# One fp32 product in place of two for the sums of squares of an expert's weights

**Trace summary.** One profiled execution on the slowest core, in us unless ns is written; L12 is line 12 of the kernel. 1 busy time (PEld: TensorE's weight loads), 2 busy tenths in 40 slices (PEclk: granted clock), 3 DMA queues, 4 the chain that ended last, 5 costly groups with the idle time before them and its releaser, 6 DMA issues.

```text
span 461.3 us, 13037 instructions
## 1 busy us (share of the span) xinstructions
PE 423.9 (92%) x4252; PEld 381.7 (83%) x4252; DVE 307.7 (67%) x539; ACT 289.0 (63%) x609; POOL 305.3 (66%) x457
## 2 busy tenths in 40 slices
PE   7606999999999999999999999999999999989980
PEld 6506988988999988999899999889999899979880
DVE  4799774877667577577577577555566667756650
ACT  6604949878687777787786675444444556655550
POOL 5632853778788878788778887876555666464361
PEclk9955899999999999999999999999999999999995
DMA  8989299456445434232243332342333332011231
GB/s 303 343 240 349 97 342 339 129 156 157 133 67 139 139 59 132 47 62 37 48 120 75 65 54 24 72 70 49 50 51 45 47 50 49 14 26 29 26 36 19
DMA packets 27178, 49.46 MB, mean 107 GB/s; under 512 B 8267, under 2 KB 21645, under 8 KB 24941
## 3 DMA queue, kind: packets, MB, share of 16 engines
q0 software_dynamic: 13632, 18.00, 24.0%
q1 hardware_dynamic: 9280, 30.45, 18.5%
q10 hardware_dynamic: 4205, 0.17, 0.5%
HBM read 40.08 MB, written 17.83 MB: 126 GB/s over the span
## 4 chain that ended last, share of the span: by engine, by line
PE 77%; DVE 7%; ACT 4%; DMA 2%; issue 2%; POOL 1%; another core or an unknown queue 0%; DVEq 0%; SPq 0%; POOLq 0%; ACTq 0%
PE bank L1295 51%; PE y_banks L1376 18%; PE bank L1255 3%; PE bank L1280 3%; DMA stage<-in_weights 2%; ACT area L800 2%; DVE area L1092 1%; PE bank L1164 1%; PE y_banks L1243 1%; DMA out<-area,cto 1%; DVE area L1090 1%; POOL out L638 1%; ACT area L824 1%; DVE stage L1117 1%; ACT w_hi L738 0%
## 5 line engine op out<-in xcount | busy, mean ns | idle before, releaser
L1295 PE MATMUL bank<-area,w_hi 128*128 128x256 f16 x1536 | 253.8, 273 | 0.3 <-issue 0.2
L1295 PE MATMUL bank<-area,w_lo 128*128 128x256 f16 x768 | 209.3, 273 | 0.0
L814 ACT ACTIVATE area<-bank,cprm 128x256 f32<-128x256 f32 (+1 forms) x264 | 131.0, 557 | 55.4 <-PE bank L1295 47.3
L1295 PEld LDWEIGHTS bank<-area,w_hi 128*128 (+1 forms) x1536 | 150.1, 98 | 17.9 <-issue 0.7
L638 POOL DMA_INDIRECT out<-area,cto x71 | 121.6, 1713 | 45.3 <-issue 21.0
L1090 DVE CAST area<-area 128x512 f16<-128x512 f32 (+1 forms) x144 | 68.0, 472 | 118.6 <-ACT area L814 105.7
L1092 DVE TENSOR_TENSOR area<-area 128x512 f16<-128x512 f32 (+1 forms) x144 | 100.8, 700 | 5.0
L603 POOL DMA_INDIRECT area<-x_ext,cfrom x65 | 72.0, 1107 | 37.9 <-POOL cfrom L598 27.9
L1376 PE MATMUL y_banks<-w_hi,area 128*128 (+1 forms) x520 | 90.7, 273 | 2.8 <-DVE area L1092 2.8
L1295 PEld LDWEIGHTS bank<-area,w_lo 128*128 (+1 forms) x768 | 75.1, 98 | 8.7
L824 ACT ACTIVATE area<-area,cw 128x256 f32<-128x256 f32 x71 | 32.2, 499 | 71.4 <-DVE area L1097 50.6
(11 more groups left out here) (205 smaller groups left out, 458.9 us busy)
## 6 DMA issues: line engine op xcount, KB each, us to landing
stage<-in_weights SPq DMA_DIRECT2D x10, 1024.0 KB
area<-in_x SPq DMA_DIRECT2D x8, 512.0 KB, 7.2
x_ext<-in_x SPq DMA_DIRECT2D x8, 512.0 KB
out<-in_x SPq DMA_DIRECT2D x8, 512.0 KB
w_lo<-in_weights SPq DMA_DIRECT2D x4, 1024.0 KB
w_hi<-in_weights SPq DMA_DIRECT2D x2, 1024.0 KB
out<-area,cto POOLq DMA_INDIRECT x71
area<-x_ext,cfrom POOLq DMA_INDIRECT x65
```

Source lines behind the costliest of these rows:

```text
L814: ins = act.activation(to[:, m * T + u * wide:m * T + (u + 1) * wide], ps_h[layer][b][:, a * T + u * wide:a * T + (u + 1) * wide], ACT.Rel ...
L1295: ins = nc.tensor.matmul(banks[m // 2][:, (m % 2) * T:(m % 2) * T + wide], weight, xp[:, cols], start=(k == 0 and n == 0), stop=(k == chun ...
```

**Old kernel.**

| what | value |
|---|---|
| time, median of 3 runs | 464.17 us (463.86 to 465.04) |
| span of the profiled execution (its own time is not listed apart) | 461.3 us |
| TensorE busy with products | 423.9 us (92%) |
| VectorE, ScalarE, GpSimd busy | 307.7, 289.0, 305.3 us |
| share of the chain that ended last | TensorE 77%, VectorE 7%, ScalarE 4% |
| mean granted TensorE clock, 40 to 66 us | 0.82 of full speed |
| the same, from 66 us on | 1.00 of full speed |

**Reference program.**

```python
def reference(x, genre_embed, rms_w, wg_W, wg_b, gg_W, gg_b, W1, b1, W2, b2, W3, b3):
    var = jnp.mean(x * x, axis=-1, keepdims=True)
    xn = rms_w * (x * jax.lax.rsqrt(var + EPS))
    gate_w = jax.nn.softmax(xn @ wg_W + wg_b + (genre_embed @ gg_W + gg_b), axis=-1)
    topk_w, topk_i = jax.lax.top_k(gate_w, 2)
    cw = jnp.sum(jax.nn.one_hot(topk_i, 8) * topk_w[..., None], axis=-2)
    h1 = jax.nn.relu(jnp.einsum('bsh,ehm->bsem', x, W1) + b1)      # 256 -> 512
    h2 = jax.nn.relu(jnp.einsum('bsem,emn->bsen', h1, W2) + b2)    # 512 -> 512
    out_e = jnp.einsum('bsen,enh->bseh', h2, W3) + b3              # 512 -> 256
    return x + jnp.einsum('bseh,bse->bsh', out_e, cw)
```

**Modification.** The two halves of layer two are added by ScalarE, in place, in column 2 of `wsq`, after an expert's last square. TensorE then makes one fp32 product with three columns in place of one with three and a second one with one column that was accumulated onto the third. The semaphore `s_wsq` counts five events for each expert instead of four.

```diff
+SUMS = 5
...
                 if i + RING == PAIRED_AT:
-                    pool.wait_ge(s_wsq, 4 * E)
+                    pool.wait_ge(s_wsq, SUMS * E)
...
             def squares(q):
                 wait_staged(act, q)
+                e = q // 2
                 for a in range(2):
                     n = 2 * q + a
                     if q < 2 * FRONT:
                         junk = unread(n * HALF, HALF)
                     else:
-                        act.wait_ge(s_wsq, n)
+                        act.wait_ge(s_wsq, n + e)
                         junk = unread_late
                     act.activation(junk, staged(q)[:, a * HALF:(a + 1) * HALF], ACT.Square,
-                                   accum_out=wsq[:, q // 2, 2 * (q % 2) + a:2 * (q % 2) + a + 1]).then_inc(s_wsq, 1)
+                                   accum_out=wsq[:, e, 2 * (q % 2) + a:2 * (q % 2) + a + 1]).then_inc(s_wsq, 1)
+                if q % 2:
+                    act.wait_ge(s_wsq, SUMS * (e + 1) - 1)
+                    act.activation(wsq[:, e, 2:3], wsq[:, e, 2:3], ACT.Identity, bias=wsq[:, e, 3:4]).then_inc(s_wsq, 1)
...
             def weight_sums(e):
-                pe.wait_ge(s_wsq, 4 * (e + 1))
+                pe.wait_ge(s_wsq, SUMS * (e + 1))
                 if e == 0:
                     pe.wait_ge(s_part, 1)
                     nc.tensor.matmul(ps_whole, ones32[:, :], part, start=True, stop=True)
                 else:
                     pe.wait_ge(s_wsc, e)
-                nc.tensor.matmul(ps_sums, ones32[:, :], wsq[:, e, 0:3], start=True, stop=False)
-                nc.tensor.matmul(ps_sums[:, 2:3], ones32[:, :], wsq[:, e, 3:4], start=False, stop=True)\
-                  .then_inc(s_sum, 1)
+                nc.tensor.matmul(ps_sums, ones32[:, :], wsq[:, e, 0:3], start=True, stop=True).then_inc(s_sum, 1)
```

**Predicted.** TensorE was taken to bound the kernel from 75 to 260 us. Six products at 0.9 to 1.4 us plus 0.1 us at expert 0 gave 1.0 to 1.5 us; taking 1.1 us gave 463.1 us, range 461.9 to 464.7 us.

**After the run.** Run time stayed within half a per cent, down by 0.4%.

| | before | after |
|---|---|---|
| time, median of 22 runs each | 464.25 us (463.24 to 465.85) | 462.56 us (461.42 to 466.5) |
| ratio, 95% interval | | 0.996 (0.9945 to 0.9975) |
| profiled execution: time, span | not listed, 461.3 us | 462.05 us, 459.7 us |

What follows compares the result with a forecast made beforehand.

Steps and rivals of the forecast that it cites:

- The six products on TensorE's path: At the sums of six of eight experts, one product fewer saves 0.14 to 0.23 us each, 0.9 to 1.4 us together.
- the kept product's own drain: At the sums, some of the hold may be this drain, so 1.1 us was taken from 1.0 to 1.5 us.
- ScalarE's addition is free in the steady stage: For the six experts, the added instruction costs nothing: ScalarE waits on VectorE there, and the sum is needed a step later.
- Expert 0 gains 0.1 us: At expert 0's sums, 0.42 us of product is removed and some 0.3 us of addition with handoff added: net gain 0.1 us.
- The clock as the way to the other side: After expert 0's wait, the clock rises 4 us later: about 2 us lost against 1.1 gained, 465.1 us; no separate chance.
- expert 1's sums: In the first tile's step, whose end is set by VectorE's table building: no gain counted.

**Why the prediction was right in direction and short in size.**

The forecast was 463.1 us, 1.1 us less than before; measured were 462.56 us, 1.7 us less (interval 1.2 to 2.6 us). That is 0.36% faster: the forecast had given more chance to a time within 0.3% of before (0.47) than to a larger gain (0.39). Its mechanism, TensorE's time for the removed products, was right and sized too small. That the time still came within 0.5 us of it is in part luck, as a shorter end of the program was not in its sum and a later start, in the profiled execution, stood against that.

**The six products on TensorE's path: right mechanism, taken too small.** The forecast saw that TensorE sets the time from 75 to 260 us and priced a removed product at 0.14 to 0.23 us, then leaned to the low side, since part of a product's hold (the time for which it keeps TensorE) might be the kept product's own drain. It is not: eight more such products for each of six experts lengthened the steady stage by 10.75 us, 0.224 us each. Six are worth 1.34 us. The stage, from the second tile's third layer to the second paired tile, fell from 309.06 to 307.91 us; a pause of 0.2 us of TensorE near 147 us took some of the gain back. With the change made for all experts but the first, an execution without that pause had 307.70 us, 1.36 us less. The chain of waits had shown the right price, 0.22 us a piece, before the change.

**ScalarE's addition is free in the steady stage: right.** With the addition in place and a second product of one column put back, the stage took 309.07 us against before's 309.06 us.

**Expert 0 gains 0.1 us: right, as far as one execution of each kernel shows.** The forecast set 0.4 us for the product against 0.3 us for the addition. From the end of the last square's read-out to the products that follow the sums, 1.35 us passed before (43.30 to 44.65 us) and 1.25 us after (43.87 to 45.12 us). With expert 0 alone changed the kernel took 464.11 us against 464.15 us, with an interval (0.9 us less to 0.6 us more) too wide to show 0.1 us.

**The clock as the way to the other side: it did not happen.** The forecast's strongest rival was that the later start at expert 0 delays the clock's rise by 4 us and costs 2 us. The granted clock rose from the 1.2 to the 2.4 GHz level at 49.2 us before and at 50.0 us after, 5.9 and 5.8 us behind TensorE's wait for the squares (the forecast had read some 4 us, too short already for the kernel before), and so no later in the work by that measure. The stretch from the landing of expert 0's weights to the second tile's third layer was 0.07 us longer after, so the 0.1 us there did not last. This stretch holds expert 1's sums too, for which the forecast counted nothing.

**The end of the program: missed.** The forecast treated everything behind the sums as carried along. In the profiled executions the stretch from the second paired tile to the end fell from 74.47 to 73.39 us, with no sum in it. TensorE's program is fetched in packets of 16 KB. Before, one of them ran 0.90 us in the midst of an output scatter-add, whose last 9 packets came 0.9 us late. The next scatter-add waited 3.82 us for the landing instead of 2.13 us. GpSimd's later work came later, and ScalarE waited 2.19 us instead of 0.82 us in the last paired tile. The change makes TensorE's program 32 instructions shorter, so the fetch comes after the landing. Putting 16 unread products into an idle time of the kernel after restored the program's length and with it waits of 3.79 us and 2.09 us and an end of 74.2 us, while the steady stage kept its gain (307.85 us). The same 16 products in the kernel before moved the fetch by 0.94 us, not far enough to miss the scatter-add, and the end there stayed at 74.2 us against the 73.4 us expected; so that the collision can be removed by the program's length alone was not shown. How the late scatter-add reaches ScalarE is not shown either: ScalarE waits for TensorE's signal at the end of a layer. It went on 2.72 us behind that layer's last product in the kernel before and 1.25 us in the kernel after, both times 0.09 to 0.16 us after GpSimd's next scatter-add instruction had ended.

So the main cause of the measured 1.7 us is TensorE's time for six products of 0.22 us, 1.34 us; the shorter end stands beside it. The gain is there with the change made for all experts but the first (462.27 us against 464.15 us), and it is gone with the products put back (465.12 us). Parts of the profiled execution sum to more than the median shows (1.15 and 1.08 us, less 0.07 us), and expert 0's weights landed 0.56 us later in that one execution. How often the collision at the end occurs in executions without a profile is open. One time stays unexplained: the kernel after with 16 unread products kept the stage's gain in its profile, and yet took 463.99 us against 463.89 us for the kernel before, with an interval of 0.8 us less to 1.0 us more.

The Trainium skill's page "Runtime: NRT & Kernel Launch", section "Instruction fetch mechanics", has engines read their program in 16 KiB blocks over a DMA queue of their own, with the cost of a boundary "mostly hidden". For TensorE the trace agrees: no product waits while the packet at 397.23 us moves. The scatter-add on another queue paid for it: 1.7 us more until its landing was answered.
The Trainium skill's page "DMA: Bandwidth & Descriptors", section "Queues, rings and completion order", says that a DMA engine turns between its queues packet by packet, each drained whole. The trace fits that: 9 of 144 small packets, a sixteenth, came 0.9 us late, behind one packet of 0.90 us; on which DMA engine a packet ran it does not tell.

**What to carry to other kernels.**

A product with one column cost TensorE its full hold, here 0.22 us in fp32, where the engine had no idle time. The chain of waits gave this price before the change, so multiply it and don't discount it without a reason. Moving the addition to ScalarE, which waited there anyway, was then free (309.07 against 309.06 us). After a change in the number of instructions of a saturated engine, compare the stretches far behind it too: here a fetch of the program fell elsewhere, and the end became 1.08 us shorter without any sum in it.

**What the runs showed of the hardware.**

- An fp32 product with one column (two passes in the trace) holds TensorE for 0.224 us at the 2.4 GHz level, eight in a row 1.78 us, where an fp16 product with 256 columns takes 0.11 us from start to start.
- One 16 KB packet of TensorE's program took 0.90 us; while it ran, 9 of the 144 packets of a scatter-add were held back by 0.9 us, and one of the 16 landing signals came 1.7 us behind the others. The landing was answered 1.7 us later (3.82 against 2.13 us).
- 32 instructions fewer in TensorE's program went with an end shorter by 1.1 us, and 32 put back far from the place took 0.8 us of it back; 32 more in the kernel before moved the end by 0.3 us only (one execution each).
- ScalarE, which waited for TensorE's signal at the end of a layer, went on 2.72 us behind the layer's last product in the kernel before and 1.25 us behind it after, just when a scatter-add instruction of GpSimd had ended (409.03 and 407.37 us); the cause is open.
